# A graph layer and an FFN over 79 tiles of rows: the order of work in the first three tiles, and the last tile's stages over its 16 rows

### Which function is being tuned?

```python
def gnn(x, src, dst, W, b):                # x is already layer-normed
    loops = arange(10000)
    src, dst = concat(src, loops), concat(dst, loops)
    deg = segment_sum(ones, dst)
    dinv = rsqrt(deg)
    msg = (x @ W)[src] * (dinv[src] * dinv[dst])[:, None]
    return relu(segment_sum(msg, dst) + b)

def ffn(x, U1, V1, b1, U2, V2, b2):        # ranks 1024 -> 256 -> 64 -> 256 -> 1024
    return gelu(x @ U1 @ V1 + b1) @ U2 @ V2 + b2

x = x + gnn(layernorm(x), src, dst, W, b)
x = x + ffn(layernorm(x), U1, V1, b1, U2, V2, b2)
```

### Which lines change?

Four things change. GpSimd's residual of tile 0 waits until the neighbour rows of tile 2 are made; it stays ahead of tile 2's low part in GpSimd's order. On VectorE the second statistics of tile 0 come behind the first statistics of tile 3, and the first bias of tile 1 comes before the mix of tile 2. On TensorE tile 1 does 42 of its products (34 before) ahead of tile 2's neighbours and the other six ahead of tile 2's `turn_y`; tile 0's `turn_x`, which stood ahead of tile 2's product, comes behind its first six matmuls, and tile 3's neighbours come behind 16 of them (10 before). For the last tile, the transposes and everything to the hidden layer run over 16 columns instead of 128, and the statistics of each half are taken directly behind the half.

```diff
-    EARLY = {1: (34, 41, 41, 48, 48), 2: (10, 27, 30, 44, 48)}
+    EARLY = {1: (42, 48, 48, 48, 48), 2: (16, 27, 30, 44, 48)}
...
-        xt_end = w_lo[:, 0:2, :].rearrange("p a d -> p (a d)").rearrange("p (k c n) -> p k c n", c=2, n=P)
-        h_end = ps_z[0:FF, H2:H2 + P]
+        xt_end = w_lo[:, 0, 0:KC * 2 * LAST].rearrange("p (k c n) -> p k c n", c=2, n=LAST)
+        h_end = ps_z[0:FF, H2:H2 + LAST]
...
+        def turned_end(h):
+            return ps_a[:, h * H2:h * H2 + KC // 2 * LAST].rearrange("p (k n) -> p k n", n=LAST)
...
# GpSimd, step
                     if in_first(m, j):
+                        pool.wait_ge(gn_ready, 3)
                         residual(m, j)
...
# ScalarE, end_transposed, end_parts, end_hidden (end_hidden_high alike)
-                    act.copy(xt_end[:, ks, 0, :], ps_a[:, h * H2:(h + 1) * H2].rearrange("p (k n) -> p k n", n=P)).then_inc(end_high, 1)
+                    act.copy(xt_end[:, ks, 0, :], turned_end(h)).then_inc(end_high, 1)
...
-                act.copy(h_lo[:, :], ps_z[FF:P, 0:2 * P]).then_inc(h_parts, 1)
+                act.copy(h_lo[:, 0:2 * LAST], ps_z[FF:P, 0:2 * LAST]).then_inc(h_parts, 1)
...
-                act.activation(h_end, h_sum[:, :], ACT.Gelu_apprx_tanh, bias=b1_t[FF:P, :], scale=1.0).then_inc(h_gelu, 1)
+                act.activation(h_end, h_sum[:, 0:LAST], ACT.Gelu_apprx_tanh, bias=b1_t[FF:P, :], scale=1.0).then_inc(h_gelu, 1)
...
# VectorE, end_bias (end_low, end_sum, end_hidden_low, end_result are cut to LAST alike)
-                for h in range(2):
-                    cols = slice(h * H2, (h + 1) * H2)
+                for h, made, value in ((0, end_summed, 1), (1, x1_ready, NT)):
+                    cols = half(h)
                     dve.wait_ge(z_ps, t * 2 + h + 1)
                     dve.tensor_tensor(ps_z[:, cols], ps_z[:, cols], b_all[:, cols], ALU.add).then_inc(end_biased, 1)
                     dve.wait_ge(end_biased, h + 1)
-                    ins = dve.scalar_tensor_tensor(x1_t[:, j, cols], ps_z[:, cols], 0.0, x_t[:, j, cols], ALU.max, ALU.add)
-                ins.then_inc(x1_ready, 1)
+                    dve.scalar_tensor_tensor(x1_t[:, j, cols], ps_z[:, cols], 0.0, x_t[:, j, cols], ALU.max,
+                                             ALU.add).then_inc(made, 1)
+                    dve.wait_ge(made, value)
+                    ins = dve.bn_stats(ln_st[:, 0, h, :], x1_t[:, j, cols])
+                ins.then_inc(f_measured, 1)
...
# VectorE, step 1
+                        statistics(0, 3)
                         second_statistics(0, 0)
-                        statistics(0, 3)
+                        add_bias(0, 1, 0)
                         if over:
                             general(0, 2)
                         mix(0, 2, over)
                         coefs(m, j)
                         low_part(0, 2)
-                        add_bias(0, 1, 0)
                         row_coefs(0, 3)
                         neighbour_rows(0, 3)
...
# VectorE, the step behind the last tile
-                        second_statistics(*final)
                         coefs(m, j)
...
# TensorE, end_turn (end_ffn_in and end_ffn_out are cut to LAST alike)
-                        mm = pe.transpose(ps_a[:, k * P:(k + 1) * P], x1n_t[:, k * P:(k + 1) * P], ident[:, :])
+                        mm = pe.transpose(turned_end(h)[:, k % (KC // 2), :], x1n_t[0:LAST, k * P:(k + 1) * P], ident[0:LAST, 0:LAST])
...
# TensorE, step
-                    piece(0)
+                    if in_first(*past):
+                        product(*now, 0, 6)
+                        turn_x(*past)
+                        product(*now, 6, cuts[1])
+                    else:
+                        piece(0)
...
-                    if exists(*before):
+                    if exists(*before) and not in_first(*before):
                         turn_x(*before)
```

More of the change, by code:

```diff
@@ L250, in gcn_ffn @@
         gn_hi, gn_lo, h_gelu, h_hi = sem("gn_hi"), sem("gn_lo"), sem("h_gelu"), sem("h_hi")
-        end_biased, end_normal, end_turned, end_high, end_low_ready, end_out, end_q = (
-            sem(n) for n in ("end_biased", "end_normal", "end_turned", "end_high", "end_low_ready", "end_out", "end_q"))
+        end_biased, end_summed, end_normal, end_turned, end_high, end_low_ready, end_out, end_q = (
+            sem(n) for n in ("end_biased", "end_summed", "end_normal", "end_turned", "end_high", "end_low_ready", "end_out", "end_q"))
         x_in = [sem(f"x_in{j}") for j in range(B)]
@@ L742, in end_hidden_high @@
                 act.wait_ge(q_ps, t)
-                act.copy(h_a[0:FF, :], h_end)
-                act.copy(h_b[0:FF, :], h_end).then_inc(h_hi, 1)
+                act.copy(h_a[0:FF, 0:LAST], h_end)
+                act.copy(h_b[0:FF, 0:LAST], h_end).then_inc(h_hi, 1)
             def step(m, j):
@@ L1073, in end_low @@
                     dve.wait_ge(end_high, h + 1)
-                    ins = dve.tensor_tensor(xt_end[:, ks, 1, :], ps_a[:, h * H2:(h + 1) * H2].rearrange("p (k n) -> p k n", n=P),
+                    ins = dve.tensor_tensor(xt_end[:, ks, 1, :], turned_end(h),
                                             xt_end[:, ks, 0, :].bitcast(F32), ALU.subtract)
@@ L1082, in end_sum @@
                 dve.wait_ge(h_gelu, t)
-                dve.tensor_tensor(h_half[:, :], ps_z[0:FF, 0:2 * P], h_lo[:, :], ALU.add).then_inc(h_halves, 1)
+                dve.tensor_tensor(h_half[:, 0:2 * LAST], ps_z[0:FF, 0:2 * LAST], h_lo[:, 0:2 * LAST], ALU.add).then_inc(h_halves, 1)
                 dve.wait_ge(h_halves, t + 1)
-                dve.tensor_tensor(h_sum[:, :], h_half[:, 0:P], h_half[:, P:2 * P], ALU.add).then_inc(h_summed, 1)
+                dve.tensor_tensor(h_sum[:, 0:LAST], h_half[:, 0:LAST], h_half[:, LAST:2 * LAST], ALU.add).then_inc(h_summed, 1)
             def end_hidden_low(m, j):
                 dve.wait_ge(h_hi, number(m, j) + 1)
-                dve.tensor_tensor(h_a[FF:P, :], h_end, h_a[0:FF, :].bitcast(F32), ALU.subtract).then_inc(h_ready, 1)
+                dve.tensor_tensor(h_a[FF:P, 0:LAST], h_end, h_a[0:FF, 0:LAST].bitcast(F32), ALU.subtract).then_inc(h_ready, 1)
             def end_result(m, j):
@@ L1096, in end_result @@
                     dve.wait_ge(end_q, h + 1)
-                    dve.tensor_tensor(x1_t[:, j, cols], ps_z[:, cols], x1_t[:, j, cols], ALU.add).then_inc(end_out, 1)
+                    dve.tensor_tensor(x1_t[0:LAST, j, cols], ps_z[0:LAST, cols], x1_t[0:LAST, j, cols], ALU.add).then_inc(end_out, 1)
             def add_bias_0(m, j):
@@ L1528, in end_ffn_in @@
                 for k in range(KC):
-                    mm = pe.matmul(ps_z[:, 0:2 * P], uv1[:, k], xt_end[:, k], start=(k == 0), stop=(k == KC - 1))
+                    mm = pe.matmul(ps_z[:, 0:2 * LAST], uv1[:, k], xt_end[:, k], start=(k == 0), stop=(k == KC - 1))
                 mm.then_inc(h_ps, 1)
@@ L1535, in end_ffn_out @@
                     cols = slice(h * H2, (h + 1) * H2)
-                    pe.matmul(ps_z[:, cols], h_a[:, :], uv2_a[:, cols], start=True, stop=False)
-                    pe.matmul(ps_z[:, cols], h_b[:, :], uv2_b[:, cols], start=False, stop=True).then_inc(end_q, 1)
+                    pe.matmul(ps_z[0:LAST, cols], h_a[:, 0:LAST], uv2_a[:, cols], start=True, stop=False)
+                    pe.matmul(ps_z[0:LAST, cols], h_b[:, 0:LAST], uv2_b[:, cols], start=False, stop=True).then_inc(end_q, 1)
             def idle_work(ps, n):
```

### Where does the old version spend its time?

The page is one execution under the profiler, slowest core; times in us unless marked ns, Lnnn a source line. Parts: engine busy times, 40 slices in busy tenths (PEclk is TensorE's granted clock), DMA queues, the critical chain, the costliest instruction groups (busy, mean ns, idle before and its releaser), DMA issues.

```text
span 1253.0 us, 21520 instructions
## 1 busy us (share of the span) xinstructions
PE 1226.3 (98%) x6402; PEld 1034.2 (83%) x6402; DVE 1102.4 (88%) x2949; ACT 683.1 (55%) x900; POOL 759.4 (61%) x582
## 2 busy tenths in 40 slices
PE   6889999999999999999999999999999999999997
PEld 5668888888888888888888888888888888888885
DVE  7888889988998988988988899888988889888876
ACT  5455555555555555555555555555555555555553
POOL 7456666666666666666666666666666666666541
PEclk7999999999999999999999999999999999999999
DMA  7212222222222222222222222222222222222101
GB/s 278 62 52 82 98 85 84 95 83 90 89 86 82 83 81 83 91 93 85 92 88 88 95 82 83 85 81 84 83 100 84 93 95 85 91 87 85 55 34 55
DMA packets 39960, 109.99 MB, mean 88 GB/s; under 512 B 12412, under 2 KB 13500, under 8 KB 39926
## 3 DMA queue, kind: packets, MB, share of 16 engines
q1 hardware_dynamic: 26054, 89.03, 19.5%
q0 software_dynamic: 13872, 20.55, 6.2%
HBM read 89.47 MB, written 41.00 MB: 104 GB/s over the span
## 4 chain that ended last, share of the span: by engine, by line
PE 92%; DVE 1%; issue 0%; ACT 0%; POOL 0%; ACTq 0%
PE ps_z L1494 67%; PE ps_q L1552 6%; PE ps_t L1514 5%; PE ps_t L1503 5%; PE ps_q L1561 3%; PE ps_a L1450 3%; PE ps_q L1562 3%; POOL gn_r L482 0%; DVE shared L1174 0%; DVE shared L1060 0%; DVE ps_z L1058 0%; DVE ln_st L962 0%; DVE xt_r L1066 0%; ACT shared L675 0%; DVE shared L1097 0%
## 5 line engine op out<-in xcount | busy, mean ns | idle before, releaser
L1494 PE MATMUL ps_z<-w_hi,yt_lo 128*128 128x512 f32 x1264 | 494.6, 391 | 0.0
L1494 PE MATMUL ps_z<-w_lo,yt_hi 128*128 128x512 f32 x1264 | 494.1, 391 | 0.0
L1494 PE MATMUL ps_z<-w_hi,yt_hi 128*128 128x512 f32 x1264 | 494.0, 391 | 0.0
L482 POOL TENSOR_TENSOR gn_r<-shared,in_tile 128x1024 fp32r<-128x1024 f32 x77 | 185.7, 2411 | 403.0 <-issue 301.9
L664 ACT CAST yt_hi<-ps_t 128x1024 fp32r<-128x1024 f32 x77 | 78.0, 1013 | 416.4 <-PE ps_t L1503 416.4
L1494 PEld LDWEIGHTS ps_z<-w_hi,yt_hi 128*128 128x128 f32 x1264 | 237.6, 188 | 51.2 <-DVE yt_lo L1163 0.3
L1494 PEld LDWEIGHTS ps_z<-w_lo,yt_hi 128*128 128x128 f32 x1264 | 237.9, 188 | 48.8
L1494 PEld LDWEIGHTS ps_z<-w_hi,yt_lo 128*128 128x128 f32 x1264 | 237.8, 188 | 48.0
L497 POOL TENSOR_TENSOR shared<-shared 128x1024 f32<-128x1024 f32 x78 | 187.5, 2403 | 12.9 <-ACT shared L669 12.8
L877 DVE BATCH_NORM_STATS2 ln_st<-shared 128x6 f32<-128x512 f32 x316 | 194.7, 679 | 0.0
L489 POOL TENSOR_TENSOR xt_r<-shared,xt_r 128x1024 fp32r<-128x1024 f32 x77 | 185.2, 2405 | 0.0
(11 more groups left out here) (236 smaller groups left out, 1628.2 us busy)
## 6 DMA issues: line engine op xcount, KB each, us to landing
shared<-in_x SPq DMA_DIRECT2D x78, 512.0 KB, 3.2
out<-shared SPq DMA_DIRECT2D x78, 512.0 KB, 2.7
shared<-in_L_gnn_W SPq DMA_DIRECT2D x8, 512.0 KB, 6.2
shared<-in_x,idx_src POOLq DMA_INDIRECT x79, 3.5
g_dinv<-dinv_dram,idx_dinv POOLq DMA_INDIRECT x78, 2.7
shared<-in_L_ffn_U SPq DMA_DIRECT2D x1, 1024.0 KB, 6.5
shared<-in_L_ffn_V SPq DMA_DIRECT2D x1, 1024.0 KB, 6.3
shared<-in_L_gnn_b SPq DMA_DIRECT2D x1, 512.0 KB, 4.3
```

Of the source, the lines that this page charges most:

```text
L482: pool.tensor_tensor(gn_r[:, :], gn_t, gn_hi_t.bitcast(F32), ALU.subtract).then_inc(gn_lo, 1)
L1494: mm = pe.matmul(ps_z[:, h * H2:(h + 1) * H2], y_part, w_part, start=(k == 0 and part == 0), stop=last)
```

### What were the times without the change?

| | |
|---|---|
| time, median of 3 | 1254.92 us (1254.44 to 1256.44) |
| time of the profiled execution | 1254.77 us |
| its span | 1253.0 us |
| TensorE busy | 1226.3 us (98%) |
| VectorE busy | 1102.4 us (88%) |
| GpSimd busy | 759.4 us (61%) |
| ScalarE busy | 683.1 us (55%) |
| chain that ended last, TensorE's share | 92% |

### What was predicted before the run?

TensorE bounds the steady loop, so only ramp and tail can give: about 2.3 us (ramp, with clock drop) and 0.75 us (tail), stated as about 3.2 us off 1254.92, so 1251.7 us, range 1250.2 to 1253.2.

### What happened to the run time?

About level: a run takes 0.25% less time than it did.

| kernel | median, us | ratio to the kernel before, 95% interval |
|---|---|---|
| before | 1254.76 (1254.35 to 1256.44) | |
| changed | 1252.26 (1251.38 to 1252.64) | 0.9975 [0.9966, 0.9984] |

The change makes the kernel faster by about a quarter of a per cent; the medians differ by 2.50 us. The profiled execution of the changed kernel took 1251.38 us, the lowest of the eight, with a span of 1249.6 us, 3.4 us less than the span of before. Five of the eight took 1252.24 to 1252.64 us at a mean granted clock of 0.985 to 0.987, the other three 1251.38 to 1251.54 us at 0.988 to 0.996; the profiled one is of the three, so the traces show 3.4 us where the medians show 2.50.

What follows compares the result with a forecast made beforehand.

Steps and rivals of the forecast that it cites:

- the 0.86 that the prediction read: Ramp: granted TensorE clock around the 2.45 us wait for the third tile's low part, said to fall to 0.86.
- The ramp's size: Ramp, counted by products done when the fourth tile's neighbours start: gain about 2.3 us with the clock drop, 3.5 without.
- The new wait: Ramp: third tile's product waits for coefficients and low part to about 72.6, near 2.9 us idle.
- the price of the slow clock: Ramp: clock expected to fall again behind the third product's new wait, costing about 1.9 us.
- the tail's 0.75 us: Tail: last tile's second layer follows the previous tile's at 1245.9 rather than 1246.81; 0.75 us taken as gain.
- The statistics between the halves: Tail: statistics moved between the last tile's halves gain nothing, for VectorE is busy there.
- 42 products instead of 34: Ramp: eight more products at about 0.23 us bring TensorE near 66.6, so no wait for the low part near 66.5.

### Why the prediction came out, and where its steps missed

**The outcome.** The forecast was 3.2 us off, to 1251.7 us; measured were 1252.26 us, ratio 0.9975 [0.9966, 0.9984]. The medians differ by 2.50 us, the spans of the two profiled executions by 3.40 us. That the number came near is in part luck, for two misses cancel: the ramp (up to the first product of the fourth tile) gave 3.03 us where the sum had 2.3, and the tail (from the start of the last product to the end of VectorE's last operation) lost 0.22 us where the sum had a gain of 0.75. The other 0.59 us of the 3.40 lie ahead of the ramp (0.12), where nothing was changed, and behind VectorE's last operation (0.47), a piece that takes 3.1 to 3.8 us in the traces whatever was changed. The prediction's own terms, 2.3 and 0.75, add to 3.05 us and not to 3.2.

**The main cause.** In the kernel before, GpSimd's residual of the first tile started at 59.48 us, 0.05 us ahead of a pair of VectorE operations on one column, and these took 2.49 us; with the residual held they take 0.35 us. TensorE then waited 2.45 us for the low part of the third tile's neighbour rows (1.55 us with nothing but the held residual and the VectorE order that goes with it), and behind the wait of 2.45 us its granted clock was down, to 0.64 over the next 4.80 us (the 0.86 that the prediction read is the mean of 12 us). With those two alone the kernel took 1251.83 us, ratio 0.9970 [0.9958, 0.9982], as much as all the changes of the ramp together (1251.73 us; before, timed beside both, 1255.71 us). In the traces the ramp is 2.64 us shorter by it, and VectorE's chain to the fourth tile's neighbour rows, which start 2.65 us earlier, shows the parts: 0.82 us because the mix of the third tile starts earlier; 1.23 us between the mix and the low part of the transposed tile, where VectorE before stood 1.14 us for ScalarE's high part, which starts when TensorE's slow transposes end; 0.60 us because the first bias no longer runs ahead of the rows. TensorE alone saves more by the clock, 1.60 us (the same work takes 3.20 us at 1.00 and 4.80 us at 0.64), but then VectorE sets the pace. This division is read from two traces; no run kept the clock up in the kernel before and changed nothing else. The Trainium skill, page "SBUF — State Buffer", section "Who interferes with whom", states that a VectorE instruction with two SBUF inputs contends with a GpSimd instruction that reads SBUF, while one with at most one SBUF input, outside the modes that use both ports, does not. The trace agrees: the pair has two inputs in SBUF and ended 0.15 us behind GpSimd's 61.87 us, and four statistics, which have a single input, took 2.46 us beside the held residual, 0.62 us for each.

**The ramp's size.** TensorE was to wait anew for the third tile's product, and the prediction had 2.3 us of gain with a fall of the clock behind that wait and 3.5 us without. The traces have 3.03 us with such a fall, and, with the tail put back as before, almost the same ramp end without one (89.79 against 89.82 us). So at the ramp's end the figure with a fall was 0.7 us too small and the one without 0.5 us too large. The new wait was right (forecast 2.9 us to 72.6, measured 2.72 us to 72.41).

**The step that failed: the price of the slow clock.** The prediction took 1.2 us off the ramp for the fall behind the new wait (it also names 1.9 us, but its two sizes of the ramp differ by 1.2). In the traces the fall cost the ramp's end next to nothing. Filling the wait with 11 matmuls whose result is not used kept the clock at 1.00 and brought the fourth tile's neighbours 0.93 us forward, but the ramp still ended at 89.81 us: VectorE, 0.44 us earlier, was held at the next coefficients by the next GpSimd operation (0.62 instead of 0.20 us), and TensorE waited 0.42 us for it. The prediction counted products at the fourth tile's neighbours, where the fall does cost 0.93 us; that was too early a place to read the gain.

**The step that failed: the tail's 0.75 us.** The prediction let the last tile's second layer follow the previous tile's directly. Measured, TensorE's wait between the two only shrank from 0.88 to 0.58 us, and the tail grew from 15.59 to 15.81 us. Three things stand against the gain. The last tile's hidden layer goes into the buffer that the previous tile's second layer still reads: the shorter ScalarE operations were done early, and the copy then waited 0.91 us for that layer's last matmul. The statistics between the halves, which the prediction put at nothing, go with an end of VectorE's chain about 0.14 us later (the coefficients end 1235.78 - 1230.47 = 5.31 us after the last product's start, against 1238.79 - 1233.62 = 5.17 us). And TensorE's clock was at 0.50 under the last four matmuls, which start 0.42 us apart instead of 0.23. The other trace that has the narrower tail with nothing put in shows the same (16.06 us), of five traces with the old tail one does (15.76 us); that the smaller work brings the fall on is not shown. With six matmuls put into TensorE's wait of 1.60 us, ahead of the previous tile's second layer, the clock stayed at 1.00 and the tail was 15.41 us, 0.18 us shorter than before: that, about the 0.30 us of the shorter wait less the 0.14 us of the statistics and not 0.75 us, is what the narrower stages are worth.

**TensorE's order.** The prediction counted on 42 products instead of 34 ahead of the third tile's neighbours to take TensorE's wait away. They do, but the gain doesn't need it: with the old order and the residual held, TensorE waits 1.55, 1.25 and 1.34 us and loses 0.54 us against the new order in the traces (0.11 us of it ahead of the ramp). The halves of the change overlap: the wait with VectorE's order gives 0.9970, TensorE's order alone 0.9986 and both 0.9970. VectorE's order matters more than it looked: the wait without it gave 1253.05 us (before beside it 1254.85 us) and a ramp that ends 0.95 us later, because VectorE's next statistics then stand 2.52 us in their queue for the later residual and the first bias runs ahead of the neighbour rows. The new TensorE order with VectorE's old one waits 3.41 us for that bias.

**What stays open.** The times of the kernel before reach from 1254.12 to 1256.52 us, those of the changed one from 1251.38 to 1252.64 us; one execution of each was traced, so how often the clock falls in the ramp and the tail was not seen.

### What carries over to other kernels?

Look in a chain of tiny VectorE operations for one that takes as long as the GpSimd operation beside it: the cure is to start the GpSimd work when VectorE has passed, and to move whatever waits for it in VectorE's queue behind other work. A wait of TensorE costs twice where the clock falls behind it, so shortening it can be worth more than its length; but read a gain where the next engine's chain ends, not at the first event that moved: here TensorE saved 1.60 us and VectorE let 1.23 us of it through. Before narrowing a tail's operations, check which buffers the stage before still reads, and whether TensorE then has enough to do.

### What did the runs show of the hardware?

TensorE's granted clock has two levels in these rows, 1.00 (2.4 GHz) and 0.50 (1.2 GHz); a value between them is the mean of a stretch. It fell behind waits of 2.45 us (kernel before), 2.72 us (changed kernel) and 3.41 us (TensorE's new order without the held residual), and held behind 2.74 us (the ramp's changes with the old tail), 2.73 us (the changed kernel with its tail wait filled), 1.99 us (kernel before) and 1.55 us (the held residual with VectorE's order): three waits of almost one length, in the same place of the same work, ended differently. The Trainium skill, page "TensorE: Matmul & The Clock Gate", section "What's actually happening", states for the start of a kernel that the number of slow matmuls differs between runs of the same kernel. Behind this wait the traces show the like: six slow products behind 2.72 us, none behind 2.74 and 2.73 us.

The clock also fell without a long wait: in the changed kernel's tail the stretch 1243 to 1245.6 us is at 0.50, and the waits there are 1.60 and 0.58 us. The old tail isn't free of it: with nothing but TensorE's new order it took 15.76 us, and the stretch from 1245.6 to 1250 us shows 0.65.
